# Moving GpSimd's gate and mask work, two VectorE convolution steps and the TensorE v transposes within a head's round

**Profiler page.** The page is one execution under the profiler, slowest core; times in us unless marked ns, Lnnn a source line. Parts: engine busy times, 40 slices in busy tenths (PEclk is TensorE's granted clock), DMA queues, the critical chain, the costliest instruction groups (busy, mean ns, idle before and its releaser), DMA issues. The chain is left out here.

```text
span 2789.6 us, 57272 instructions
## 1 busy us (share of the span) xinstructions
PE 2473.0 (89%) x21359; PEld 1679.6 (60%) x21550; DVE 2256.1 (81%) x4556; ACT 1890.5 (68%) x4303; POOL 661.3 (24%) x964
## 2 busy tenths in 40 slices
PE   5899999999999999997872799999889999999778
PEld 3688887788877888785442344444444444444445
DVE  4577777776677777764997899999999999999766
ACT  4566555555555665542661699999999999999822
POOL 2444444434443444430662000000000000000000
PEclk9999999999999999998995899999999999999889
DMA  2001011100001011101430599999999999999710
GB/s 52 15 22 23 23 24 24 24 20 22 22 13 24 21 24 23 24 9 39 104 95 17 101 198 200 199 201 202 197 194 198 197 197 200 204 196 202 172 49 12
DMA packets 926284, 263.88 MB, mean 95 GB/s; under 512 B 882485, under 2 KB 920121, under 8 KB 925241
## 3 DMA queue, kind: packets, MB, share of 16 engines
q1 hardware_dynamic: 926008, 260.21, 45.5%
HBM read 43.72 MB, written 15.08 MB: 21 GB/s over the span
## 5 line engine op out<-in xcount | busy, mean ns | idle before, releaser
L1955 DVE TENSOR_REDUCE gmax<-a_ps 128x1 f32<-128x512 f32 (+1 forms) x1664 | 1004.2, 662 | 18.8 <-PE a_ps L1852 9.2
L1930 ACT ACTIVATE prob<-e_ps,bias,sq_all 128x1024 int16<-128x1024 f32 (+1 forms) x896 | 981.5, 1096 | 41.6 <-PE e_ps L1862 41.3
L1862 PE MATMUL e_ps<-K,Q3T 128*128 128x512 bf16 (+1 forms) x1601 | 483.5, 374 | 86.5 <-ACT prob L1930 57.4
L1852 PE MATMUL a_ps<-K,Q3T 128*128 128x512 bf16 (+1 forms) x1536 | 512.1, 374 | 14.0 <-DMA K<-k_parts 12.5
L920 DVE SCALAR_TENSOR_TENSOR conv<-raw,cw,conv 128x1024 f32<-128x1024 f32 x192 | 287.1, 1496 | 62.0 <-ACT conv L746 60.1
L1862 PEld LDWEIGHTS e_ps<-K,Q3T 128*128 128x128 bf16 x1664 | 126.1, 97 | 285.2 <-ACT prob L1930 233.0
L1878 PEld LDWEIGHTS o_ps<-Vq,pT 128*128 128x128 f16 (+1 forms) x6528 | 227.1, 96 | 97.2 <-DMA pT<-prob 21.6
L1852 PEld LDWEIGHTS a_ps<-K,Q3T 128*128 128x128 bf16 x1664 | 151.6, 97 | 155.8 <-DVE gmax L1955 38.3
L1878 PE MATMUL o_ps<-Vq,pT 128*128 128x16 bf16 (+1 forms) x6528 | 232.4, 170 | 12.1 <-DMA pT<-prob 11.1
L437 PE MATMUL pj<-xnT,wk 128*128 128x512 f32 x512 | 238.5, 605 | 1.1 <-PEq L75 0.9
L745 ACT COPY raw<-pj 128x512 f32<-128x512 f32 x128 | 74.8, 585 | 212.0 <-PE pj L437 212.0
(11 more groups left out here) (251 smaller groups left out, 4565.8 us busy)
## 6 DMA issues: line engine op xcount, KB each, us to landing
wk<-in_L_attn_W_qkvz SPq DMA_DIRECT2D x16, 768.0 KB, 4.4
K<-k_parts SPq DMA_DIRECT2D x16, 600.4 KB, 6.9
k_parts<-k3T SPq DMA_DIRECT2D x25, 384.0 KB, 4.1
cx<-in_ctx SPq DMA_DIRECT2D x25, 256.0 KB, 4.0
pT<-prob SPq DMA_TRANSPOSE x384, 3.9
wo<-in_L_attn_W_out SPq DMA_DIRECT2D x16, 256.0 KB, 2.7
lane_n_dram<-NT SPq DMA_DIRECT2D x256, 8.0 KB, 1.5
lane_n<-lane_n_dram SPq DMA_DIRECT2D x16, 128.0 KB, 2.0
```

The source lines that it names most:

```text
L1852: nc.tensor.matmul(a_ps[(i % UNITS + k) % ARING][:, 0:ga(k).stop - ga(k).start], Q3T[:, which(j, i), t * P:(t + 1) * P], K[hp][:, ga(k)], ...
L1862: last = nc.tensor.matmul(e_ps[(i + k) % 2][:, s - lo:e - lo], Q3T[:, which(j, i), t * P:(t + 1) * P], K[hp][:, s:e], start=True, stop=True)
L1930: nc.scalar.activation(prob[parity(i)][:, ge(k)], e_ps[(i + k) % 2][:, 0:ge(k).stop - ge(k).start], ACT.Exp, bias=bias[parity(i)][:, 0:1], ...
L1955: nc.vector.tensor_reduce(gmax[parity(i)][:, k:k + 1], a_ps[(i % UNITS + k) % ARING][:, 0:ga(k).stop - ga(k).start], AX_X, ALU.max).then_i ...
```

**Old kernel.**

- median of three runs: 2795.63 us (2791.72 to 2798.61)
- the profiled execution's own time: 2791.72 us
- span of the profile: 2789.6 us
- PE busy over the span: 2473.0 us (89%)
- DVE busy: 2256.1 us (81%)
- ACT busy: 1890.5 us (68%)
- POOL busy: 661.3 us (24%)
- granted TensorE clock, mean: 0.971

**Task.**

```python
q, k, v = silu(causal_conv4(x_norm @ W_qkvz)) # z is the gate part of W_qkvz
q, k = l2norm(q) * DK ** -0.5, l2norm(k)
g = -exp(A_log) * softplus(a + dt_bias); beta = sigmoid(b)
def step(state, (qt, kt, vt, gt, bt)):
    state = state * exp(gt)
    delta = (vt - kt @ state) * bt
    state = state + outer(kt, delta)
    return state, qt @ state
core = core * rsqrt(mean(core**2) + EPS) * norm_weight * silu(z)
x = x + core @ W_out
```

**Patch.** TensorE's three groups of v transposes each come later in its order: the first behind the turns of chunk 0, the last two behind the second output projection. On VectorE, the second and third convolution step of tile 3 each come one step of the rule earlier. On GpSimd, the masks of head n+2 are made behind `invert` of head n+1 and not ahead of it, together with the copy of the end gates; and the wait for VectorE's addition to x at the head of the round is gone. The wait for the segment sums moves to the last step of `invert`, and one semaphore is merged into another. The arithmetic is the same.

```diff
--- before.py
+++ after.py
@@ -294,7 +294,7 @@
         pj_free = [sem(f"pj_free{i}") for i in range(2)]
         g_full = [sem(f"g_full{g}") for g in range(NG)]
         gm_ready = sem("gm_ready")
-        cw_ready, gk_ready, egk_ready = sem("cw_ready"), sem("gk_ready"), sem("egk_ready")
+        cw_ready, gk_ready = sem("cw_ready"), sem("gk_ready")
         nt_ready = [sem(f"nt_ready{g}") for g in range(NG)]
         at_ready = [sem(f"at_ready{g}") for g in range(NG)]
         pool_step = sem("pool_step")
@@ -690,23 +690,22 @@
                 gates_z(n, par, 3)
                 for g in range(HV, NG):
                     from_state(n, par, g, qT)
-                if stage:
-                    v_tokens(m, 0, 0)
                 for g in range(HV, NG):
                     solve(n, par, g)
                 for g in range(HV):
                     turn(n, g)
+                if stage:
+                    v_tokens(m, 0, 0)
                 for g in range(HV, NG):
                     outputs(n, g)
                 project_out(n, j, par, 0, 0)
                 if stage:
                     v_tokens(m, 0, 1)
-                turn(n, HV)
+                for g in range(HV, NG):
+                    turn(n, g)
+                project_out(n, j, par, 0, 1)
                 if stage:
                     v_tokens(m, 1, 0)
-                turn(n, HV + 1)
-                project_out(n, j, par, 0, 1)
-                if stage:
                     v_tokens(m, 1, 1)
                 project_out(n, j, par, 1, 0)
                 if not stage:
@@ -930,7 +929,7 @@
                 dve.wait_ge(k2_ready, m + 1)
                 nc.vector.reciprocal(rk2[:], k2[:]).then_inc(dve_step, 1)
                 dve.wait_ge(dve_step, m + 1)
-                dve.wait_ge(gk_ready, 2 * m + 2)
+                dve.wait_ge(gk_ready, 3 * m + 3)
                 for h in range(HV):
                     last = nc.vector.tensor_tensor(wgt[par][:, h], bk[:, h], rk2[:], ALU.mult)
                 last.then_inc(w_ready, 1)
@@ -1022,7 +1021,6 @@
             def right_side(n, par, g):
 
                 h = g % HV
-                dve.wait_ge(egk_ready, n + 1)
                 dve.wait_ge(g_full[g], n * G_STEPS[1] + KS_STEP)
                 nc.vector.tensor_tensor(R[g][:], v3(bank[g]), per_b(egk[par], 1, h), ALU.mult).then_inc(r_ready[g], 1)
                 dve.wait_ge(r_ready[g], 2 * n + 1)
@@ -1111,17 +1109,17 @@
                     convolve(m, mp, 3, range(0, 1))
                 for g in range(HV, NG):
                     right_side(n, par, g)
+                if stage:
+                    convolve(m, mp, 3, range(1, 2))
+                    q_numbers(m, mp)
                 for g in range(HV, NG):
                     keep_qs(n, par, g)
                 for g in range(HV):
                     gate(n, par, g)
                 if stage:
-                    convolve(m, mp, 3, range(1, 2))
-                    q_numbers(m, mp)
+                    convolve(m, mp, 3, range(2, 3))
                 for g in range(HV, NG):
                     weigh(n, par, g)
-                if stage:
-                    convolve(m, mp, 3, range(2, 3))
                 for g in range(HV):
                     rms(n, par, g)
                 if stage:
@@ -1152,17 +1150,11 @@
                 nc.gpsimd.tensor_copy(cw[par][:, 1:2, :], cw_all[:, bass.ds(m, 1), :])
                 nc.gpsimd.tensor_copy(cw[par][:, 2:4, :], cw_all[:, bass.ds(m * HV + 2 * NK, HV), :]).then_inc(cw_ready, 1)
 
-            def end_gates(m, par):
-
-                nc.gpsimd.tensor_copy(egk[par][:].rearrange("p h c b -> p (h c b)"),
-                                      EG_all[:, bass.ds(m * NG * B, NG * B)]).then_inc(egk_ready, 1)
-
-            def gates(m):
-
-                for src, dst in ((G_all, gk), (B_all, bk)):
+            def gates(m, par):
+                for src, dst in ((G_all, gk), (B_all, bk), (EG_all, egk[par])):
                     nc.gpsimd.tensor_copy(dst[:].rearrange("p h c b -> p (h c b)"),
                                           src[:, bass.ds(m * NG * B, NG * B)]).then_inc(gk_ready, 1)
-                pool.wait_ge(gk_ready, 2 * m + 1)
+                pool.wait_ge(gk_ready, 3 * m + 1)
                 for g in range(NG):
                     nc.gpsimd.tensor_tensor(gm[g][:], consts[:, C_GT:C_GT + P].unsqueeze(1).broadcast_to([P, B, P]),
                                             per_b(gk, g // HV, g % HV), ALU.mult).then_inc(gm_ready, 1)
@@ -1217,6 +1209,7 @@
                                             lane_n[:, j:j + 1, r:SUB].broadcast_to([P, r, t]), ALU.mult).then_inc(lane_step, 1)
                     pool.wait_ge(lane_step, m * LANE_STEPS + 2 * j + 2)
                     if j == SUB - 2:
+                        after_segments(m)
                         if not isinstance(m, int) or m > 0:
                             after_solve(m - 1)
                     last = nc.gpsimd.tensor_tensor(lane_w[:, 0:r, r:SUB], lane_w[:, 0:r, r:SUB], product, ALU.subtract)
@@ -1232,24 +1225,18 @@
 
             pool.wait_ge(small_in, 32)
             taps(0, 0)
-            gates(0)
-            end_gates(0, 0)
+            gates(0, 0)
             taps(1, 1)
             for c in range(NC):
                 clear(c)
-            after_segments(0)
-            gates(1)
-            end_gates(1, 1)
             invert(0)
+            gates(1, 1)
 
             def body(n, j, par, stage, stage2):
-                reach(pool, out_free, 2 * (n * NG - 1))
                 for g in range(NG):
                     products(n, par, g)
                 if stage2:
                     taps(n + 2, par)
-                    after_segments(n + 1)
-                    gates(n + 2)
                 for g in range(HV):
                     decay(n, par, g)
                 if stage:
@@ -1257,7 +1244,7 @@
                     invert(n + 1)
                     clear(1)
                 if stage2:
-                    end_gates(n + 2, par)
+                    gates(n + 2, par)
             each_head(body)
 
 

```

**Forecast.** The prediction took TensorE, running the delta rule, as the bound. It summed 0.5 - 0.2 + 0.4 = 0.7 us a round, 10.5 us over 15 rounds, to 2806 us, range 2793 to 2823.

**Effect.** New time over old: 1.0137, so slower.

| | before | after |
|---|---|---|
| median | 2793.68 us (4 runs) | 2830.30 us (4 runs, 2829.35 to 2837.51) |
| ratio to before | | 1.0137, interval 1.0120 to 1.0153 |
| span of the profile | 2789.6 us | 2827.9 us |

The account below looks back on a forecast made before the run.

Parts of the forecast that it names:

- TensorE bounds the round: Steady round: TensorE busy 75.01 of 76.90 us, only 1.89 us idle, so any new wait adds to the end one for one.
- The contention on GpSimd's side: Masks and products beside the gates of chunk 1: the gates, reading SBUF twice, stretch by 0.4 us or so a round.
- The reordering on TensorE and VectorE: Moved convolution steps and v transposes: about +0.5 us a round at solves and outputs, then about -0.2 us later.
- The new wait of the solves: Solves of chunk 1 wait for qs evictions, now behind a 1.27 us convolution step on VectorE: 0.8 us.
- the wait of the outputs: One 1.27 us convolution step stays ahead of the weighing, so of the outputs' 0.88 us wait about 0.5 us stays.
- the waits of TensorE for the gates (0.54 us) and for x (0.31 us): Transposes no longer fill the 0.54 us gate wait, but two groups cover the following wait on x: about -0.2 us.
- The convolution steps that are relieved of company: VectorE convolution steps that get relief from GpSimd's work precede no TensorE wait, so no gain was counted.
- The path named for the other side: Fillings work better and contention misses the gates: -0.6 us a round, 2787 us; chance of faster 0.10.
- both fillings: On the path to the other side, the turns' 0.54 us wait and some of the outputs' 0.88 us wait vanish.

**Why the prediction was wrong: the size of the contention, and the sign of the reordering.**

The main cause of the measured loss: the change took away GpSimd's wait for VectorE's addition to x, so GpSimd's products ran beside two small rms instructions of VectorE that each read two tiles in SBUF, and these took 1.06 and 1.21 us where they took 0.15 and 0.13 us. TensorE, which bounds the rounds, then waited 1.86 us a round for x ahead of its third output projection, where it had waited 0.31 us. Putting the wait back alone brought the changed kernel from 2830.3 to 2800.2 us; keeping the change whole and replacing the small instruction by a reciprocal with one SBUF read, its scale and added term left out, brought it to 2799.1 us; taking only that wait from the kernel before cost 36.4 us. These runs agree, so this cause is shown. A second one is shown as well: GpSimd's masks ran beside VectorE's gates of chunk 1 (its multiplication of the outputs by the gate z). With the products and the masks both put behind the wait, the kernel took 2781.7 us, 18.5 us less than with the products alone.

Point by point:

- TensorE bounds the round, and each new wait of it adds to the end. Right. Its idle time went from 1.89 to 3.96 us a round, 2.07 us, or 31 us over 15 rounds of the 36.6 us. The rest of the growth of a round, from 76.9 to 79.3 us, is in PE's busy time (75.01 to 75.34 us), whose matmul ends are modelled.
- The contention on GpSimd's side was put at 0.4 us a round, for the gates of chunk 1 alone. This is the step that failed. The mechanism was right, the size was not. The masks beside the gates cost 1.37 us of VectorE (2.65 against 1.28 us), and with the products behind their wait they are worth 2800.2 less 2781.9 us, 18.3 us or 1.2 us a round. The products beside the rms, which the sum left out altogether, are worth 2830.3 less 2800.2 us, 30.1 us or 2.0 us a round. The 0.4 us came from no row. The row that the prediction named beside it, two convolution steps in 3.97 us where one alone takes 1.27 us, gives 0.7 us for each, and so 1.4 us for two gates. And the prediction looked for long instructions that could stretch and passed over one of 0.13 us, whose wait is as long as what GpSimd is at.
- The reordering on TensorE and VectorE was put at a cost of 0.3 us a round (0.5 less 0.2; the terms of the 0.5, 0.8 and 0.5 less 0.88, make 0.42). It gains: alone it took the kernel from 2793.6 to 2781.9 us, 0.8 us a round. The new wait of the solves was well sized (0.8 us expected, 10.3 us in 13 rounds measured). But the wait of the outputs fell from 0.88 to 0.31 us, where 0.5 us was expected to stay, and the waits of TensorE for the gates (0.54 us) and for x (0.31 us) vanished, where the prediction took off 0.2 us for both. What was missed is that the last convolution step of the tile left the stretch between the weighing and the gates, so the gates came 1.23 us sooner after the outputs (2.79 against 4.02 us). That this alone, and not the moved transposes, does away with both waits was not tried. Of the four groups of v transposes only two change their place: the one that stood ahead of the solves, and the third, which now stands behind the second output projection, where the fourth stood already. So one group more covers the wait on x, and not two.
- The convolution steps that are relieved of company shorten nothing. Right: their mean fell from 1496 to 1342 ns, and the kernel got slower. With masks and products both moved to where they stretch only convolution steps, the kernel took 2781.7 us.
- The path named for the other side, both fillings working better and no contention at the gates, with -0.6 us a round, describes the kernel with the new order alone, which was 0.8 us a round faster. The change as a whole also moved GpSimd's work, so that its sum came out as -0.8 + 1.2 + 2.0 = 2.4 us a round.

The parts don't add freely. GpSimd's part alone cost 57.9 us, and together with the order, worth -11.7 us alone, the sum would be 46.2 us and not 36.6 us. In that kernel TensorE's wait for x was 2.29 or 2.30 us in each of 14 rounds; behind it, in 11 of them, the granted clock fell to 0.50, which is 1.2 GHz, eight matmuls took 2.37 to 3.50 us and not 1.97 us, and the round was 1.65 us longer than in the other three, where the clock stayed at 1.00 behind the same wait. That is some 18 us. In the changed kernel the wait at the same place is 1.86 or 1.87 us and the loop keeps the full clock. That the different place of one v transpose group alone makes this difference was not tried, and what set the 3 rounds apart from the 11 is open. Without these 18 us the two parts would add to 28 us, 8 us less than the measured 36.6 us. One thing that the traces show there: the two gates that meet the masks took 2.14 us with GpSimd's part alone, where the later gates start 0.89 us after the masks, and 2.65 us in the changed kernel, where they start 0.38 us after them. Whether that is the rest was not tried.

**What to carry to other kernels.**

When work of GpSimd is moved, list every VectorE instruction in its new neighbourhood that reads two tiles in SBUF, the tiny ones first: each can wait for what GpSimd is at, so here an instruction of 0.13 us cost a microsecond more, where a convolution step of 1.27 us cost 0.7 us more (3.97 us for two). A semaphore wait that seems to be needed for no data can be what keeps the two engines apart; look for which instructions would meet without it. Park such GpSimd work beside VectorE instructions that no one waits for, even if both get slower there.

**What the runs showed of the hardware.**

- A VectorE instruction over 128x4 elements with two SBUF reads took 1.06 and 1.21 us beside a GpSimd tensor_tensor of 1.27 us, and 0.13 to 0.15 us without it; a reciprocal of the same size beside the same work took 0.15 and 0.17 us, and the longest of 52 took 0.167 us.
- GpSimd was held as well: its product of 1.27 us took 2252 ns in the median where it met convolution steps of VectorE.
- TensorE's granted clock fell to 0.50 in 11 of 14 rounds just behind a wait of 2.29 or 2.30 us, and stayed at 1.00 in the other 3 behind a wait of the same length. In the changed kernel, with a wait of 1.86 or 1.87 us there, it stayed at 1.00 in all 14 rounds.
